# Set-up of a one-core transformer kernel: four token transfers, normalisations shared with ScalarE, eight part slots, stores that run past a block's end

## The chip, the cores and the metric

The kernel runs on one core of one Trainium2 chip. The metric is the device time of one execution in microseconds (us); the time of a kernel is the median of its runs. The core has TensorE (PE: matmuls; its weight loads are listed apart as PEld), VectorE (DVE), ScalarE (ACT), GpSimd (POOL) and SyncE (SP), which here only issues DMA transfers. SBUF is the working memory, PSUM takes what TensorE writes.

## The reference

The input is x, 4 batches of 1024 tokens of 128 features. It is normalised per token, and two branches are added to it: a causal attention with 16 heads of 8 features whose q and k are normalised over all 128 features, and a stack of six layers of windowed attention and gated feed-forward.

```python
def _layernorm(t, scale):                      # in the attention branch
    mu = jnp.mean(t, axis=-1, keepdims=True)
    var = jnp.var(t, axis=-1, keepdims=True)
    return (t - mu) * jax.lax.rsqrt(var + LN_EPS) * scale
qkv = jnp.einsum('bsd,de->bse', x, W_qkv)
q, k, v = jnp.split(qkv, 3, axis=-1)
q, k = _layernorm(q, q_scale), _layernorm(k, k_scale)
scores = jnp.einsum('bshd,bthd->bhst', q / jnp.sqrt(Hd), k)      # causal mask, softmax, times v, W_out
...
for i in range(DEPTH):                         # DEPTH = 6
    x = attn_layer(shift_tokens(x), ...) + x
    x = ffn_layer(shift_tokens(x), ...) + x
...
xn = _layernorm(x, axis=-1)
return x + _L0_attn_ref(xn, ...) + _L0_ffn_ref(xn, ...)
```

## The kernel before

The program is a row of blocks. At the end of a block all five engines meet (in the rows these meetings show as the branch lines L87 and L192), so a block starts when the last engine of the block before is done.

**Block 1, `prepare`.** SP loads all tokens with one transfer (`xtok`, L106), then the identity matrix (`ident`, L107) and the attention's weights. DVE waits for tokens and identity together, takes statistics of 32 chunks of 128 tokens (L119, L122), computes 1/sqrt(variance) in small steps and writes the normalised tokens (L128); PE transposes them (L138) and ACT copies them to `xb` (L147).

**Block 2, the first half of `attention`.** First, PE projects each chunk to q, k, v (L244), ACT copies these out of the bank (L297, L298), DVE takes statistics of q and k (L261, L264) and their 1/sqrt(variance). Meanwhile POOL clears the buffers of the attention (L320 to L326). Then come 16 *turns* (`N_TURNS`), q and k in alternation, each for 512 tokens: DVE normalises four 128x128 pieces in place (L276), PE transposes them into one PSUM bank (L252), ACT scales the bank into an f32 buffer `full` (L306) and rounds that to bf16, the first part (L308); DVE subtracts the part from `full` (`rest`, L284), ACT rounds the rest to bf16, the second part (L312), POOL subtracts again for the third (L332), and SP stores the three parts to DRAM (L223, 384 KB). Each turn uses one of four slots of `full`, `parts` and `rest`. Three bf16 parts stand for one f32 number.

From turn 5 on (`FIRST_BACK`), SP also issues loads of the first *stack*: `load_stack` (L189) reads parts of q and k of batch 0 back, into eight partitions each, 64 KB a transfer; nine calls of two transfers fill the stack of one group of four heads. At the block's end SP waits until every store has landed (L234, L235).

**Block 3, the second half of `attention`.** SP first issues the 54 loads for the stacks of groups 1 to 3 of batch 0. PE waits for the stack of group 0 and computes row maxima of scores (L482, L485, into a ring of three banks that DVE reduces, L669) for group 0, then (step 1) maxima for group 1 beside the scores of group 0 (L506), and so on. POOL copies `xb` to `xa` first (L653, L655). After attention the six layers follow in `windowed` (lines over 840), and `finish` adds and stores.

Of the kernel before, what the change touches and what calls it, by code (L numbers as in the profile page):

```python
# [20 lines left out]
ALU = mybir.AluOpType  # L21
# [3 lines left out]
P = 128  # L25
B, S, D = 4, 1024, 128
# [58 lines left out]
def prepare(nc, t):  # L85

    with ExitStack() as ctx:  # L87
# [7 lines left out]
        x_loaded = ctx.enter_context(nc.semaphore("pre_x_loaded"))  # L95
# [9 lines left out]
        def _(sp):  # L105
            sp.dma_start(t.xtok[:], t.x.rearrange("b (c p) d -> p (b c) d", p=P)).then_inc(x_loaded, 16)  # L106
            sp.dma_start(t.ident[:], t.ident_d).then_inc(x_loaded, 16)  # L107
# [5 lines left out]
            sp.wait_ge(x_loaded, 32)  # L113
# [18 lines left out]
        def _(pe):  # L132
            for n in range(CHUNKS // 4):
# [21 lines left out]
def attention(nc, t):  # L155
# [6 lines left out]
    with ExitStack() as ctx:  # L162
# [17 lines left out]
        FIRST_BACK = 5  # L180
# [11 lines left out]
        with ExitStack() as pre:  # L192
# [3 lines left out]
            def psem(name):  # L196
# [8 lines left out]
            SLOTS = 4  # L205
            full = [psb(f"full{n}", [P, 512]) for n in range(SLOTS)]
            parts = [psb(f"parts{n}", [P, 3, 512], BF16) for n in range(SLOTS)]
            rest = [psb(f"rest{n}", [P, 512]) for n in range(SLOTS)]
# [3 lines left out]
            turned, scaled, rested, parted, last_part = (psem("turned"), psem("scaled"), psem("rested"), psem("parted"),  # L212
                                                         psem("last_part"))
            stored = [psem(f"stored{n}") for n in range(SLOTS)]
# [4 lines left out]
            def _(sp):  # L219
                for n in range(N_TURNS):  # L220
# [5 lines left out]
                    if n == FIRST_BACK:  # L226
                        sp.wait_ge(filled, 1)
                        for m in range(SLOTS):
                            sp.wait_ge(stored[m], 16)
                    if n >= FIRST_BACK:  # L230
                        for part in range(9):
                            if FIRST_BACK + part * (N_TURNS - FIRST_BACK) // 9 == n:
                                load_stack(sp, 0, 0, part // 3, part % 3)
# [22 lines left out]
            def _(dve):  # L256
# [13 lines left out]
                nc.vector.tensor_scalar(cols[:, 0:1], cols[:, 0:1], float(AHD) ** -0.5, None, ALU.mult).then_inc(cols_ready, 1)  # L270
# [1605 lines left out]
```

## Time and profile before

| | us |
|---|---|
| median of 3 runs | 3897.81 (3894.65 to 3899.23) |
| the profiled execution | 3900.27 |
| its span (first to last instruction) | 3898.5 |
| busy in the span: PE / DVE / ACT / POOL | 3697.8 / 3220.9 / 2893.9 / 3065.0 |

The profiled execution took 2.5 us more than the median and its span is 1.8 us shorter than its own time. All starts in the rows count from the span's first instruction. Busy times of TensorE overlap, since matmuls are pipelined; the granted clock is given as a share of 2.4 GHz.

### The profile page before, as it was taken

How to read it: one execution, taken by the hardware profiler on the slowest of the kernel's cores; microseconds unless marked ns; L12 is line 12 of the kernel's file. 1: busy time of each engine (PE TensorE's matmuls, PEld its weight loads, DVE VectorE, ACT ScalarE, POOL GpSimd, SP SyncE). 2: the span in 40 equal slices, each digit the busy share in tenths (PEclk: the TensorE clock that was granted, in tenths of full speed). 3: DMA queues.
4: the chain of work that ended last, by engine and by line, in shares of the span. 5: the costliest groups of instructions: out<-in, count | busy, mean ns of one | idle time of the engine just before them, and what ended most of it. 6: DMA issues, size and time to landing. Idle time of an engine off the chain costs nothing. (4 is left out here: it accounts for less than half of the span.)

```text
span 3898.5 us, 173964 instructions
## 1 busy us (share of the span) xinstructions
PE 3697.8 (95%) x65792; PEld 2516.8 (65%) x65792; DVE 3220.9 (83%) x6438; ACT 2893.9 (74%) x5873; POOL 3065.0 (79%) x3927
## 2 busy tenths in 40 slices
PE   4899997899999999999999999999999999999997
PEld 2344443577777777777777777777777777777775
DVE  7787884788888888888888888888888888888885
ACT  5466665677777777777777777777777777777774
POOL 4211111889999999999999999999999999999993
PEclk7799998999999999999999999999999999999998
DMA  2422211222222322223222232222232222222222
GB/s 78 75 38 38 38 26 34 80 67 65 65 65 70 87 63 63 64 63 91 64 64 65 65 85 72 65 65 65 65 91 62 64 63 63 74 64 65 65 66 56
DMA packets 176134, 250.64 MB, mean 64 GB/s; under 512 B 46726, under 2 KB 65796, under 8 KB 175108
## 3 DMA queue, kind: packets, MB, share of 16 engines
q1 hardware_dynamic: 176004, 248.94, 26.1%
q8 instruction: 77, 1.26, 0.1%
q14 instruction: 53, 0.43, 0.0%
HBM read 39.08 MB, written 8.39 MB: 12 GB/s over the span
## 5 line engine op out<-in xcount | busy, mean ns | idle before, releaser
L1075 PE MATMUL w_ring<-w_wqkv,w_xs 128*128 (+1 forms) x2304 | 1155.5, 604 | 23.3 <-DMA w_scales<-in_L_ffn_k_scale 19.1
L1466 POOL TENSOR_TENSOR w_qr<-w_raw,w_tc 128x512 f32<-128x512 f32 x384 | 490.4, 1277 | 163.9 <-PE w_ring L1095 157.3
L1480 POOL TENSOR_TENSOR w_qr<-w_qr,w_qrot 128x512 f32<-128x512 f32 x384 | 573.1, 1492 | 0.0
L1075 PEld LDWEIGHTS w_ring<-w_wqkv,w_xs 128*128 128x128 f32 x2304 | 378.2, 191 | 189.3 <-issue 161.1
L1473 POOL TENSOR_TENSOR w_qrot<-w_raw,w_tc 128x512 f32<-128x512 f32 x384 | 486.3, 1278 | 0.0
L1151 PEld LDWEIGHTS w_ring<-w_pts,w_vw 64*64 64x64 f32 x24576 | 378.4, 135 | 96.2 <-issue 96.2
L669 DVE TENSOR_REDUCE a_row_max<-a_ring 128x1 f32<-128x512 f32 (+3 forms) x608 | 361.4, 655 | 87.1 <-PE a_ring L485 62.3
L1266 ACT ACTIVATE w_ksq<-w_ring 128x512 f32<-128x512 f32 x384 | 229.5, 598 | 273.1 <-PE w_ring L1075 273.1
L598 ACT ACTIVATE a_probs<-a_wide 128x512 f32<-128x512 f32 (+1 forms) x608 | 313.8, 582 | 157.3 <-PE a_wide L506 154.7
L638 POOL TENSOR_SCALAR_AFFINE_SELECT a_probs<-a_probs 128x512 f32<-128x512 f32 x128 | 81.6, 638 | 437.2 <-ACT a_probs L598 437.2
L1151 PE MATMUL w_ring<-w_pts,w_vw 64*64 64x32 f32 x24576 | 400.1, 220 | 7.1 <-issue 5.5
L1488 POOL TENSOR_TENSOR w_qr<-w_qr,w_rn 128x512 f32<-128x512 f32 x384 | 398.0, 1047 | 0.0
L1496 POOL TENSOR_TENSOR w_kr<-w_kr,w_rn 128x512 f32<-128x512 f32 x384 | 397.3, 1046 | 0.0
L1165 PEld LDWEIGHTS w_ring<-w_ot,w_wo 128*128 128x128 f32 x3072 | 365.1, 192 | 47.6 <-issue 42.9
L1165 PE MATMUL w_ring<-w_ot,w_wo 128*128 128x128 f32 x3072 | 374.5, 275 | 1.6 <-ACT w_ot L1352 1.2
L1610 DVE TENSOR_TENSOR w_kr<-w_ring,w_turn 128x512 f32<-128x512 f32 x384 | 264.3, 688 | 132.5 <-PE w_ring L1085 132.3
L1595 DVE TENSOR_TENSOR w_turn<-w_ring,w_tc 128x512 f32<-128x512 f32 x384 | 264.7, 689 | 130.5 <-ACT w_ksq L1266 105.2
L1642 DVE TENSOR_TENSOR w_p<-w_p,w_rinv 128x512 f32<-128x512 f32 x384 | 310.1, 827 | 3.0
L1118 PEld LDWEIGHTS w_ring<-w_kt,w_qt 64*32 64x32 f32 x24576 | 254.0, 105 | 88.6 <-issue 88.5
L1345 ACT COPY w_pts<-w_ring 128x512 f32<-128x512 f32 x384 | 215.1, 586 | 127.4 <-PE w_ring L1130 127.3
L1273 ACT ACTIVATE w_qsq<-w_ring 128x512 f32<-128x512 f32 x384 | 230.8, 601 | 101.5 <-PE w_ring L1075 100.4
L1616 DVE TENSOR_REDUCE w_mx<-w_ring 128x8 f32<-128x512 f32 x384 | 247.5, 686 | 58.7 <-PE w_ring L1118 48.3
(158 smaller groups left out, 8649.8 us busy)
## 6 DMA issues: line engine op xcount, KB each, us to landing
w_vw<-w_v SPq DMA_DIRECT2D x1152, 128.0 KB, 2.3
w_vw<-w_v SPq DMA_DIRECT2D x768, 64.0 KB, 2.0
a_q_stack<-q_parts SPq DMA_DIRECT2D x144, 64.0 KB
a_k_stack<-k_parts SPq DMA_DIRECT2D x144, 64.0 KB
w_wqkv<-in_L_ffn_Wqkv SPq DMA_DIRECT2D x6, 1536.0 KB, 6.0
q_parts<-ap_parts SPq DMA_DIRECT2D x8, 384.0 KB, 3.5
k_parts<-ap_parts SPq DMA_DIRECT2D x8, 384.0 KB, 3.4
w_wo<-in_L_ffn_Wo SPq DMA_DIRECT2D x12, 256.0 KB, 3.2
```

The costliest lines, as they stand in the source:

```text
L598: nc.scalar.activation(probs[kc % 2][:, h0:h0 + heads, lo:hi], src, ACT.Exp).then_inc(exp_done, 1)
L669: nc.vector.tensor_reduce(dst, src, AX.X, ALU.max).then_inc(r_done, 1)
L1075: nc.tensor.matmul(bank(what, i, u)[:], xs[u][:], rhs, start=True, stop=True).then_inc(done, 1)
L1151: mm = nc.tensor.matmul(out[HD * e:HD * (e + 1), P * n + BAND * w:P * n + BAND * (w + 1)], vw[u][keys, w, at:at + HD], pts[e][keys, n, BAN ...
L1165: mm = nc.tensor.matmul(bank("wo", 0, u)[:, 0:P], wo[:, n, :], ot[n // 4][:, (n % 4) * P:(n % 4 + 1) * P], start=(n == 0), stop=(n == 7))
L1466: nc.gpsimd.tensor_tensor(by_head(qr[i][:]), by_head(raw[i][:]), wide(table(u, Q_COS)), ALU.mult).then_inc(q_straight[i], 1)
L1473: nc.gpsimd.tensor_tensor(halves(qrot[i][:]), swapped(raw[i][:]), split_table(u, Q_SIN), ALU.mult).then_inc(q_rotated[i], 1)
L1480: nc.gpsimd.tensor_tensor(qr[i][:], qr[i][:], qrot[i][:], ALU.add).then_inc(q_added[i], 1)
L1488: nc.gpsimd.tensor_tensor(by_head(qr[i][:]), by_head(qr[i][:]), factor, ALU.mult).then_inc(q_normal[i], 1)
L1496: nc.gpsimd.tensor_tensor(by_head(kr[i][:]), by_head(kr[i][:]), factor, ALU.mult).then_inc(k_normal[i], 1)
L1595: nc.vector.tensor_tensor(halves(turn[i][:]), swapped(bank("k", i, u)[:]), split_table(u, K_SIN), ALU.mult).then_inc(k_turned_half[i], 1)
L1642: nc.vector.tensor_tensor(p[u][e][:], p[u][e][:], per_head(rinv[:, 8 * e:8 * e + 8]), ALU.mult).then_inc(divided[e], 1)
```

## The change

Four things change in blocks 1 and 2, and one wait moves to block 3. The diff is cut to these.

1. The tokens are loaded with four transfers, one for each batch (8 chunks), with a semaphore each; DVE waits for a batch before its first chunk. The identity has its own semaphore, for which PE waits.
2. In a turn DVE normalises one of the four pieces, ACT the other three, as `rstd * x + shift` with a new small tile `shift = -mean * rstd`. ACT does so two turns ahead.
3. `full` is gone: ACT writes the first part (bf16, scaled) straight from the bank, and DVE computes the rest from the bank too. A bank is free for PE when the rest is done (before: when `full` was written).
4. There are eight slots of parts and three of rests. The nine loads of the first stack are issued after turns 5, 6, 7, 8, 9, 9, 10, 10, 11 (before: 5, 6, 7, 8, 9, 11, 12, 13, 14).
5. SP no longer waits for the stores at the end of block 2, but at the start of block 3, ahead of the 54 loads.

```diff
-            sp.dma_start(t.xtok[:], t.x.rearrange("b (c p) d -> p (b c) d", p=P)).then_inc(x_loaded, 16)
-            sp.dma_start(t.ident[:], t.ident_d).then_inc(x_loaded, 16)
+            for b in range(B):
+                some = slice(b * (S // P), (b + 1) * (S // P))
+                sp.dma_start(t.xtok[:, some, :], t.x[b].rearrange("(c p) d -> p c d", p=P)).then_inc(x_loaded[b], 16)
+            sp.dma_start(t.ident[:], t.ident_d).then_inc(ident_loaded, 16)
...
-            dve.wait_ge(x_loaded, 32)
             for c in range(CHUNKS):
+                if c % (S // P) == 0:
+                    dve.wait_ge(x_loaded[c // (S // P)], 16)
...
+        STORED_FIRST = 4
+        LOADS_AFTER = (5, 6, 7, 8, 9, 9, 10, 10, 11)
+        SLOTS = 8
...
-                for n in range(SLOTS):                                   # SP, end of block 2
-                    sp.wait_ge(stored[n], 16 * (N_TURNS // SLOTS))
...
-                        pe.wait_ge(scaled, n - 3)
-                    pe.wait_ge(normal, 4 * n + 4)
+                        pe.wait_ge(rested, n - 3)
+                    pe.wait_ge(normal, n + 1)
+                    pe.wait_ge(act_normal, 3 * n + 3)
...
+                nc.vector.scalar_tensor_tensor(shift[:], mean_var[:, :, 0], -1.0, rstd[:], ALU.mult, ALU.mult).then_inc(shifts_ready, 1)
                 for n in range(N_TURNS + 2):
                     if n < N_TURNS:
-                        for k in range(4):
+                        for k in range(1):
...
-                        if unit >= SLOTS:
-                            dve.wait_ge(last_part, unit - SLOTS + 1)
-                        nc.vector.tensor_tensor(rest[s][:], full[s][:], parts[s][:, 0, :], ALU.subtract).then_inc(rested, 1)
+                        if unit >= RESTS:
+                            dve.wait_ge(last_part, unit - RESTS + 1)
+                        nc.vector.scalar_tensor_tensor(rest[unit % RESTS][:], bank[unit % 4][:], cols[:, unit % 2:unit % 2 + 1],
+                                                       parts[unit % SLOTS][:, 0, :], ALU.mult, ALU.subtract).then_inc(rested, 1)
...
+                def normalise(n):                                        # ACT
+                    for k in range(1, 4):
+                        c, w = 4 * (n // 2) + k, n % 2
+                        m = 2 * c + w
+                        nc.scalar.activation(qk[:, w, c, :], qk[:, w, c, :], ACT.Identity, bias=shift[:, m:m + 1],
+                                             scale=rstd[:, m:m + 1]).then_inc(act_normal, 1)
...
+                normalise(0)
+                normalise(1)
                 for n in range(N_TURNS):
...
-                        act.wait_ge(rested, n - SLOTS + 1)
-                        act.wait_ge(stored[s], 16 * (n // SLOTS))
-                    nc.scalar.activation(full[s][:], bank[n % 4][:], ACT.Copy, scale=cols[:, n % 2:n % 2 + 1]).then_inc(scaled, 1)
-                    act.wait_ge(scaled, n + 1)
-                    nc.scalar.copy(parts[s][:, 0, :], full[s][:]).then_inc(parted, 1)
+                        act.wait_ge(stored[n % SLOTS], 16 * (n // SLOTS))
+                    nc.scalar.activation(parts[n % SLOTS][:, 0, :], bank[n % 4][:], ACT.Copy, scale=cols[:, n % 2:n % 2 + 1]).then_inc(parted, 1)
+                    if n + 2 < N_TURNS:
+                        normalise(n + 2)
                     if n >= 1:
...
+                        second_part(n - 1)
+                second_part(N_TURNS - 1)
...
         @block.sync                                                       # block 3
         def _(sp):
+            for n in range(SLOTS):
+                sp.wait_ge(stored[n], 16 * (N_TURNS // SLOTS))
             for hg in range(1, GROUPS):
```

On ACT, in the turns, two turns of before read as follows (`ap_bank` is the PSUM bank of transposed pieces, `a_cols` the scales; the name in brackets is what the instruction waits for):

```order
L306 ACTIVATE ap_full<-ap_bank,a_cols 128x512 [waits ap_stored0,ap_rested,ap_turned]
L308 CAST ap_parts<-ap_full 128x512 [waits ap_scaled]
L312 CAST ap_parts<-ap_rest 128x512 [waits ap_rested]
L306 ACTIVATE ap_full<-ap_bank,a_cols 128x512 [waits ap_stored1,ap_rested,ap_turned]
L308 CAST ap_parts<-ap_full 128x512 [waits ap_scaled]
L312 CAST ap_parts<-ap_rest 128x512 [waits ap_rested]
```

The same place in the changed kernel, two turns and the last two, where nothing is left to normalise:

```order
L324 ACTIVATE ap_parts<-ap_bank,a_cols 128x512 [waits a_stored5,ap_turned]
L309 ACTIVATE ap_qk<-ap_qk,ap_shift,ap_rstd 128x128 x3
L314 CAST ap_parts<-ap_rest 128x512 [waits ap_rested]
L324 ACTIVATE ap_parts<-ap_bank,a_cols 128x512 [waits a_stored6,ap_turned]
L314 CAST ap_parts<-ap_rest 128x512 [waits ap_rested]
L324 ACTIVATE ap_parts<-ap_bank,a_cols 128x512 [waits a_stored7,ap_turned]
L314 CAST ap_parts<-ap_rest 128x512 [waits ap_rested] x2
```

Of three large instructions one is gone, three small ones have come between the two that are left, and the wait of ACT for its own result has gone. On DVE, at the start of the turns, before:

```order
L270 TENSOR_SCALAR a_cols<-a_cols 128x1
L276 TENSOR_SCALAR ap_qk<-ap_qk,ap_mean_var,ap_rstd 128x128 x12
L284 TENSOR_TENSOR ap_rest<-ap_full,ap_parts 128x512
L276 TENSOR_SCALAR ap_qk<-ap_qk,ap_mean_var,ap_rstd 128x128 x4
L284 TENSOR_TENSOR ap_rest<-ap_full,ap_parts 128x512
```

and in the changed kernel:

```order
L275 TENSOR_SCALAR a_cols<-a_cols 128x1
L276 SCALAR_TENSOR_TENSOR ap_shift<-ap_mean_var,ap_rstd 128x64
L282 TENSOR_SCALAR ap_qk<-ap_qk,ap_mean_var,ap_rstd 128x128 x3
L289 SCALAR_TENSOR_TENSOR ap_rest<-ap_bank,a_cols,ap_parts 128x512
L282 TENSOR_SCALAR ap_qk<-ap_qk,ap_mean_var,ap_rstd 128x128
L289 SCALAR_TENSOR_TENSOR ap_rest<-ap_bank,a_cols,ap_parts 128x512
```

One normalisation stands between two rests where four stood, and the rest reads the bank. On SP, around the end of block 2 (a branch of `L192` or `L200` is the end of the block), before:

```order
L223 DMA k_parts<-ap_parts 128x3x512 [waits ap_last_part]
L192 UNCONDITIONAL_BRANCH [waits ap_stored2,ap_stored3,ap_stored1,ap_stored0]
L454 UNCONDITIONAL_BRANCH [waits barrier_Pool_Activation_PE_DVE_SP_release]
L189 DMA a_q_stack<-q_parts 8x4x1024
```

and in the changed kernel:

```order
L230 DMA k_parts<-ap_parts 128x3x512 [waits ap_last_part]
L200 UNCONDITIONAL_BRANCH
L469 UNCONDITIONAL_BRANCH [waits barrier_Pool_Activation_PE_DVE_SP_release]
L197 DMA a_q_stack<-q_parts 8x4x1024 [waits a_stored4,a_stored5,a_stored3,a_stored6,a_stored2,a_stored7,a_stored1,a_stored0]
```

The wait for the stores has moved across the border, onto the first of the 54 loads.

## Rows read from the trace of the kernel before

**Rows 1.** The turns: us, busy PE, PEld, DVE, ACT, POOL, granted clock, DMA share, GB/s

```profile
62.70:105.60 42.90, 17.23 (x64) 11.44 (x64) 38.68 (x83) 30.19 (x48) 18.92 (x16) 0.50 0.52 153
```

**Rows 2.** Timeline of block 1: start, duration, engine, line

```profile
0.88 0.90 SPq L106 DMA_DIRECT2D xtok<-in_L_attn_x  x1
11.25 6.29 DVE L119 BATCH_NORM_STATS2 pre_stats<-xtok 128x6 f32<-128x128 f32 x32 [11.25 <-DMA ident<-const_ident]
```

**Rows 3.** DMA issue of the tokens: KB of a row's piece, us to landing

```profile
xtok<-in_L_attn_x SPq DMA_DIRECT2D x1, 0.5 KB, 10.0
```

**Rows 4.** Timeline of the turns on all engines: the first, and one in the middle

```profile
62.67 0.15 DVE L270 TENSOR_SCALAR a_cols<-a_cols 128x1 f32<-128x1 f32 x1
65.18 0.69 ACT L306 ACTIVATE ap_full<-ap_bank,a_cols 128x512 f32<-128x512 f32 x1 [10.39 <-PE ap_bank L252]
...
76.72 0.68 DVE L284 TENSOR_TENSOR ap_rest<-ap_full,ap_parts 128x512 f32<-128x512 f32 x1
77.32 2.05 DVE L276 TENSOR_SCALAR ap_qk<-ap_qk,ap_mean_var,ap_rstd 128x128 f32<-128x128 f32 x4
77.43 0.62 ACT L312 CAST ap_parts<-ap_rest 128x512 bf16<-128x512 f32 x1 [0.61 <-DVE ap_rest L284]
78.07 0.69 ACT L306 ACTIVATE ap_full<-ap_bank,a_cols 128x512 f32<-128x512 f32 x1
78.13 1.17 POOL L332 TENSOR_TENSOR ap_parts<-ap_rest,ap_parts 128x512 bf16<-128x512 f32 x1 [1.41 <-ACT ap_parts L312]
79.30 0.68 DVE L284 TENSOR_TENSOR ap_rest<-ap_full,ap_parts 128x512 f32<-128x512 f32 x1
```

**Rows 5.** DVE's normalisations: ns min/median/max

```profile
L276 DVE TENSOR_SCALAR ap_qk<-ap_qk,ap_mean_var,ap_rstd x64: 331/336/1319, 62.7 to 98.7; 128x128 f32<-128x128 f32 x64
```

**Rows 6.** Copies of ACT by shape: busy us, mean ns

```profile
L297 ACT COPY ap_qk<-ap_bank 128x256 f32<-128x256 f32 x32 | 11.9, 373 | 3.7 <-PE ap_bank L244 0.5
L298 ACT COPY a_v_all<-ap_bank 128x128 f32<-128x128 f32 x32 | 8.7, 271 | 0.0
```

**Rows 7.** ACT's timeline around 2011 and 67 us, for start-to-start times

```profile
2011.59 0.57 ACT L1379 ACTIVATE w_xnf<-w_ring,w_vecs 128x256 f32<-128x256 f32 x1
2012.04 0.60 ACT L1291 COPY w_v<-w_ring 128x512 f32<-128x512 f32 x1
...
67.66 0.61 ACT L312 CAST ap_parts<-ap_rest 128x512 bf16<-128x512 f32 x1
68.18 0.68 ACT L306 ACTIVATE ap_full<-ap_bank,a_cols 128x512 f32<-128x512 f32 x1
```

**Rows 8.** Timeline of the end of block 2 and the start of block 3

```profile
101.29 0.69 ACT L306 ACTIVATE ap_full<-ap_bank,a_cols 128x512 f32<-128x512 f32 x1
103.22 2.27 POOL L332 TENSOR_TENSOR ap_parts<-ap_rest,ap_parts 128x512 bf16<-128x512 f32 x2 [0.72 <-ACT ap_parts L312]
105.62 0.41 SPq L223 DMA_DIRECT2D k_parts<-ap_parts  x1
111.78 0.27 PE L482 MATMUL a_ring<-a_k_stack,a_q_stack 96*128 96x128 bf16 x1 [10.53 <-PEq L192]
133.62 0.26 PE L482 MATMUL a_ring<-a_k_stack,a_q_stack 96*128 96x128 bf16 x1
```

**Rows 9.** Waits of SP's queue, 100 to 115 us: total us, times, longest

```profile
SPq L235 <- DMA q_parts<-ap_parts: 3.0, 1, 3.0
SPq L235 <- DMA k_parts<-ap_parts: 2.2, 1, 2.2
```

**Rows 10.** Stretches as in rows 1: DMA in the late turns, and at the start of block 3

```profile
104.00:108.00 4.00, 0.00 (x0) 0.00 (x0) 0.00 (x0) 0.01 (x1) 1.49 (x2) 0.50 0.92 263
112.00:120.00 8.00, 7.46 (x36) 3.45 (x33) 7.17 (x13) 0.00 (x0) 7.71 (x4) 0.62 0.48 70
120.00:128.00 8.00, 7.58 (x29) 2.37 (x28) 8.00 (x15) 0.00 (x0) 0.00 (x0) 0.60 0.54 74
```

More of the change, by code:

```diff
@@ L94, in prepare @@
         turned = [ctx.enter_context(nc.psum_tensor(f"pre_turned{i}", [P, 512], F32)) for i in range(2)]
-        x_loaded = ctx.enter_context(nc.semaphore("pre_x_loaded"))
+        x_loaded = [ctx.enter_context(nc.semaphore(f"pre_x_loaded{b}")) for b in range(B)]
+        ident_loaded = ctx.enter_context(nc.semaphore("pre_ident_loaded"))
         stats_done = ctx.enter_context(nc.semaphore("pre_stats_done"))
@@ L179, in attention @@
         stacked = [sem(f"stacked{n}") for n in range(GROUPS)]
-        FIRST_BACK = 5
+        STORED_FIRST = 4
+        LOADS_AFTER = (5, 6, 7, 8, 9, 9, 10, 10, 11)
+        SLOTS = 8
+        stored = [sem(f"stored{n}") for n in range(SLOTS)]
         TWO_ONES = struct.unpack("<f", struct.pack("<I", 0x3F803F80))[0]
@@ L204, in attention @@
             half = psb("half", [P, 2 * CHUNKS])
-            SLOTS = 4
-            full = [psb(f"full{n}", [P, 512]) for n in range(SLOTS)]
+            shift = psb("shift", [P, 2 * CHUNKS])
+            RESTS = 3
             parts = [psb(f"parts{n}", [P, 3, 512], BF16) for n in range(SLOTS)]
-            rest = [psb(f"rest{n}", [P, 512]) for n in range(SLOTS)]
+            rest = [psb(f"rest{n}", [P, 512]) for n in range(RESTS)]
             bank = [pre.enter_context(nc.psum_tensor(f"ap_bank{n}", [P, 512], F32)) for n in range(4)]
@@ L211, in attention @@
             link, normal, cols_ready, filled = psem("link"), psem("normal"), psem("cols_ready"), psem("filled")
-            turned, scaled, rested, parted, last_part = (psem("turned"), psem("scaled"), psem("rested"), psem("parted"),
-                                                         psem("last_part"))
-            stored = [psem(f"stored{n}") for n in range(SLOTS)]
+            turned, rested, parted, last_part = psem("turned"), psem("rested"), psem("parted"), psem("last_part")
+            shifts_ready, act_normal = psem("shifts_ready"), psem("act_normal")
             LOADED = 16 * 5
@@ L224, in _ @@
                                  ).then_inc(stored[n % SLOTS], 16)
-                    if n == FIRST_BACK:
+                    if n == LOADS_AFTER[0]:
                         sp.wait_ge(filled, 1)
-                        for m in range(SLOTS):
+                        for m in range(STORED_FIRST):
                             sp.wait_ge(stored[m], 16)
[L230 to L233, printed above, removed]
-                for n in range(SLOTS):
-                    sp.wait_ge(stored[n], 16 * (N_TURNS // SLOTS))
+                    for part in range(9):
+                        if LOADS_AFTER[part] == n:
+                            load_stack(sp, 0, 0, part // 3, part % 3)
             @block.tensor
@@ L331, in _ @@
                     pool.wait_ge(parted, min(2 * n + 3, 2 * N_TURNS))
-                    nc.gpsimd.tensor_tensor(parts[s][:, 2, :], rest[s][:], parts[s][:, 1, :], ALU.subtract
+                    nc.gpsimd.tensor_tensor(parts[s][:, 2, :], rest[n % RESTS][:], parts[s][:, 1, :], ALU.subtract
                                             ).then_inc(last_part, 1)
```

14 lines of the change are left out of this document (6 added, 8 removed).

## The prediction, made before the changed kernel ran

> **What bounds the kernel now.** I read the page first, for the span, and then only the first 140 us: the change touches nothing after the first loads of block 3, and blocks follow each other with a meeting of all engines, so what the set-up saves is saved in full unless block 3 gives it back. In the timeline of block 1 the reader is to see that SP issues the token transfer at 0.88 us and that no engine that needs tokens works until 11.25, when DVE takes all 32 statistics in 6.29 us [rows 2]. The token transfer had landed 10.0 us after its issue, at 10.9 [rows 3]; the wait ended with the identity, 0.35 later.
>
> The turns (62.7 to 105.6) are next. No engine is full there: PE 17.2, ACT 30.2, POOL 18.9 of 42.9 us, and DVE's 38.7 is inflated [rows 1]. One turn shows why. From one rest to the next there are 79.30 - 76.72 = 2.58 us, and they are a chain: rest (0.68), ACT's rounding of it (L312, from 77.43, 0.62), POOL's subtraction (78.13, 1.17), the next rest at 79.30, exactly at POOL's end [rows 4]. The next rest doesn't need POOL's result. It stands behind the fourth normalisation of DVE, and of these the longest took 1319 ns where the median took 336 [rows 5]: the four together run from 77.32 to 79.37, past POOL's end, although four of 0.26 would be done at 78.4. So a normalisation that meets POOL's subtraction waits for all of it. The turns are bound by the sum rest + rounding + POOL, not by an engine.
>
> The Trainium skill, "SBUF — State Buffer", on the port pair that VectorE and GpSimd share, has the same: a VectorE instruction in a 2-port mode (tensor_scalar can be one) or with two SBUF inputs and a GpSimd one exclude each other for a whole instruction. The trace agrees for L276. By that rule the new rest, with one input in PSUM, is free of POOL.
>
> The last part: SP issues the last store at 105.62 and is done with the issue at 106.03; it then waits 3.0 + 2.2 us for stores [rows 9], and PE's first matmul of block 3 is at 111.78 [rows 8]. All engines wait these 5.7 us.
>
> **The change part by part.** All times are on the clock of the execution shown (3900.27, span 3898.5), and the difference is put on the median, 3897.81, since it is a difference within the set-up. First *the tokens*. The data rate stays what it is, so the last quarter still lands at about 10.9; the quarters arrive some 2 us apart, and DVE needs 6.29/4 = 1.57 for each, so it keeps pace. The last eight statistics start at 10.9 and not at 11.25 + 4.72 = 15.97. That takes **5.0 us** off, and since DVE's chain is the path to the end of block 1, everything after it moves. Identity and weights land long before PE and ACT need them. Bounds: 0.3, if the four transfers end together; 5.1 at most.
>
> *The tile `shift`* is one more DVE instruction of some 0.2 us before ACT can begin; its cover is nothing, it is on the path.
>
> *A turn on ACT.* Each instruction's row is longer than its start-to-start time: L312 is 0.61 long and L306 follows after 0.52 [rows 7]. So I use start-to-start times when nothing is waited for. The conversion from the bank: 0.69 [rows 4] less 0.10 is 0.59. The second part: 0.52. The three normalisations are of a kind that isn't in the set-up: scale and bias both from tiles, 128 columns. The nearest row is L1379, the same function with both from tiles and 256 columns: 2011.59 to 2012.04 is 0.45 [rows 7]; 128 columns less are 373 - 271 = 102 ns less [rows 6], which gives 0.35, and I take 0.37, since L1379 reads PSUM and these read SBUF. From below: a copy of 128 columns without tiles, 0.27 less 0.10 = 0.17 [rows 6]; from above: L1379 whole, 0.45. Three are 1.11, and a turn of ACT is 0.59 + 1.11 + 0.52 = **2.22 us**. From turn 8 on, one more wait (for a slot's store): L306 with three waits follows L312 after 78.07 - 77.43 = 0.64 [rows 4], with one after 0.52, so 0.06 a wait.
>
> ACT bounds the turn if the others are shorter. PE and POOL have 17.2/16 = 1.1 and 1.17 a turn. DVE has one normalisation (0.26) and one rest (0.68 as now; not in the trace with a bank and a scale, but L284's length is that of 512 elements). Its rest of turn n follows ACT's conversion at 0.6 of ACT's turn, and its normalisation comes at about 1.3, when POOL, which starts at the end of ACT's turn and takes 1.17, is done. Even one full wait for POOL makes 2.1, under 2.22. ACT normalises two turns ahead, so the transposes are ready. What was the chain is off the path: rests need ACT only.
>
> Here a rule speaks against the change. The Trainium skill, "ScalarE: Activation LUTs", Rules for kernel authors, sends multiplications and additions to VectorE. Its figures (186 ns + 0.833 a column, 93 for each pointer operand, 93 overlap) make a normalisation of ScalarE 0.39, and the turn 2.27 instead of 2.22, 0.7 us later in all. The rows bear the rule out one by one, 0.26 on DVE against some 0.37, and it would hold if an engine's work bounded the turn; here a chain does.
>
> The sum of the turns: ACT starts at 63.0; six normalisations take 2.2, and the first transposes are read at 63.0 + 1.1 + 1.2 (from the last of turn 0's pieces to L306, as before: 65.18 less 62.74 + 4 x 0.26) = 65.3, say 65.4 against 65.18. Turn 0 is 0.59 + 1.11 = 1.70 (no second part), turns 1 to 13 are 13 x 2.22 = 28.9, six waits 0.4, turn 14 (nothing left to normalise) 1.1. The last conversion starts at 97.5, where it started at 101.29 [rows 8]. From there to POOL's end it was 105.49 - 101.29 = 4.2; now 0.65 + 0.7 + 0.65 + 1.17 + 0.2 of gaps = 3.4, one rounding less. POOL ends at 100.9, not 105.49: **4.6 us**.
>
> *The border.* Then SP issues the last store from 101.05 to 101.45, and all engines meet: from the end of SP's wait (106.03 + 5.2 = 111.25) to the first matmul it took 0.5. Block 3 starts at 101.95, not 111.78: of these 9.8 us, 4.6 are the turns and **5.2** the wait.
>
> *What that wait turns into.* Behind it on SP now stand the 54 loads. The last store lands 5.6 us after its issue, at 106.7. Group 1 needs 18 of them, 18 x 64 KB = 1.18 MB; at 70 GB/s to 120 and 74 after [rows 10] they were done at 120 + 0.62/0.074 = 128.4, 16.6 after their first issue; now at 123.3. PE first uses that stack 133.62 - 111.78 = 21.8 us after the block's start [rows 8], now at 123.8. The load is hidden by half a microsecond where it was hidden by 5.2. This is what is late next: each microsecond that the last store takes more is then one more for everything. Eight slots only remove a wait of ACT for landings; at 5.6 us to landing and four slots it would have had 4 x 2.2 less the 3.4 us from conversion to store, which is near enough that I count neither gain nor loss.
>
> Sum: 5.0 + 4.6 + 5.2 = 14.8; 3897.8 - 14.8 = **3883.0 us**, 0.38% less.
>
> **The rivals.**
> *ScalarE's normalisations are cheaper*, 0.17 each: 0.6 a turn, 14 x 0.6 = 8.4 us. Against it: L1379, whose length shows that tiles cost. Part of it would come back through the queue, about 3: 3878. Dearer, 0.45: 14 x 0.24 = 3.4 more, 3886.5.
> *The DMA queue falls behind.* Turns 5 to 11 now carry seven stores (2.75 MB) and all 18 loads (1.18 MB) in 7 x 2.22 = 15.5 us: 253 GB/s. The most that a stretch shows is 263 at a share of 0.92 [rows 10]. It is near full, then four turns bring stores alone. If it is 3 us behind at the end, group 1 comes 2.5 late: 3885.5; if 6, 3888.5.
> *The four token transfers end together.* Then only 0.3 is won there: 3887.7. For it: all use the same 16 engines. Against it: they are issued in order by one queue.
> *Slower: ACT loads its function table at each switch* between the scaled copy and the identity function with bias. A load takes 1.28 us in this trace where ACT does load one (before L147). Two a turn in 14 turns are 36 us, less the 14.8: 3919. It decides from 18 such loads on (1.28 x 18 = 23 = 14.8 and the 7.8 that count as slower). Against it: L1379 stands between a copy and an exponential without one, and the instruction order shows none in the turns. The Trainium skill, "ScalarE: Activation LUTs", Table sets, says that identity and copy are in every set; by that it can't happen.
>
> **How the numbers follow.** A measurement of this kernel can tell about 0.2%, 7.8 us, from no change: 3890.0 is the border. Forecast as summed (3880 to 3886) 0.58; cheaper normalisations 0.09; dearer 0.08; queue behind 0.15; tokens together 0.07; slower by the tables 0.01, by something that I don't see 0.02. Only the last ones, and a queue or tokens case with a second miss, stay above 3890: faster 0.89, same 0.09, slower 0.02. The range goes from the cheap case, 3877.5, to a queue 6 us behind together with dearer normalisations, 3891.
>
> **What would show it.** DVE's first statistics near 5 us, and the last near 12.4; no normalisation of DVE over 0.4 us; start-to-start of the conversions on ACT 2.2 (they are 2.58); no idle time of ACT in the turns; the block's first matmul near 97 (101.95 less 5.0); the last store landing 5 to 6 us after its issue, and PE not waiting for the stack of group 1 at 119. The turns wrong: a period set by another engine, or ACT waiting for rests. The border wrong: PE idle before step 1, with SP's wait for stores ahead of it. The granted clock is 0.50 in the turns and 0.5 to 0.6 in the first 25 us of block 3 [rows 1, 10]; if it rose at another point than before, block 3 would differ by a microsecond or two either way, and I count nothing for it.

## The result, and the profile after

| | before | after |
|---|---|---|
| median of 18 runs each, us | 3899.00 (3894.65 to 3901.24) | 3889.31 (3885.32 to 3894.35) |
| ratio, 95% interval | | 0.9978 [0.9971, 0.9985] |
| the profiled execution, us | 3900.27 | 3889.99 |
| its span, us | 3898.5 | 3888.3 |

The changed kernel is faster by 8.6 us (0.22%; the interval is 5.8 to 11.3 us); the medians lie 9.7 apart, the profiled executions 10.3. The forecast 3883.0 asked for 14.8. The time lies in the range, and about 5 us of the gain are missing.

**Block 1**, from the timeline of the kernel after (start, duration, engine, line), beside [rows 2]:

```profile
0.82 4.43 SPq L109 DMA_DIRECT2D xtok<-in_L_attn_x  x4
5.39 1.65 DVE L123 BATCH_NORM_STATS2 pre_stats<-xtok 128x6 f32<-128x128 f32 x8 [5.39 <-DMA xtok<-in_L_attn_x]
7.19 1.64 DVE L123 BATCH_NORM_STATS2 pre_stats<-xtok 128x6 f32<-128x128 f32 x8 [0.16 <-DMA xtok<-in_L_attn_x]
9.00 1.64 DVE L123 BATCH_NORM_STATS2 pre_stats<-xtok 128x6 f32<-128x128 f32 x8 [0.17 <-DMA xtok<-in_L_attn_x]
10.80 1.64 DVE L123 BATCH_NORM_STATS2 pre_stats<-xtok 128x6 f32<-128x128 f32 x8 [0.16 <-DMA xtok<-in_L_attn_x]
12.36 1.28 DVE L126 BATCH_NORM_AGGREGATE pre_mean_var<-pre_stats 128x2 f32<-128x6 f32 x18
```

In the kernel before, the same next step of DVE started at 17.44:

```profile
17.44 2.21 DVE L122 BATCH_NORM_AGGREGATE pre_mean_var<-pre_stats 128x2 f32<-128x6 f32 x32
```

The quarters arrive 1.8 us apart, and DVE waits 0.16 us for each: it keeps pace with the transfer, and the last byte comes when it came before.

**The turns**, the timeline around turn 7, beside [rows 4], and then the two kinds of normalisation by length, beside [rows 5]:

```profile
73.06 0.69 ACT L324 ACTIVATE ap_parts<-ap_bank,a_cols 128x512 bf16<-128x512 f32 x1
73.25 1.16 POOL L347 TENSOR_TENSOR ap_parts<-ap_rest,ap_parts 128x512 bf16<-128x512 f32 x1 [1.09 <-ACT ap_parts L314]
73.65 1.26 ACT L309 ACTIVATE ap_qk<-ap_qk,ap_shift,ap_rstd 128x128 f32<-128x128 f32 x3
73.79 0.75 DVE L289 SCALAR_TENSOR_TENSOR ap_rest<-ap_bank,a_cols,ap_parts 128x512 f32<-128x512 f32 x1 [1.24 <-ACT ap_parts L324]
74.45 0.34 DVE L282 TENSOR_SCALAR ap_qk<-ap_qk,ap_mean_var,ap_rstd 128x128 f32<-128x128 f32 x1
74.80 0.61 ACT L314 CAST ap_parts<-ap_rest 128x512 bf16<-128x512 f32 x1
75.31 0.69 ACT L324 ACTIVATE ap_parts<-ap_bank,a_cols 128x512 bf16<-128x512 f32 x1
```

```profile
L309 ACT ACTIVATE ap_qk<-ap_qk,ap_shift,ap_rstd x48: 478/490/521, 57.6 to 90.1; 128x128 f32<-128x128 f32 x48
L282 DVE TENSOR_SCALAR ap_qk<-ap_qk,ap_mean_var,ap_rstd x16: 335/338/343, 57.4 to 87.9; 128x128 f32<-128x128 f32 x16
```

ACT is never idle: conversion to conversion is 75.31 - 73.06 = 2.25 us. DVE now waits for ACT (1.24 us before the rest), and no normalisation of DVE takes over 0.343 us: none meets POOL.

**The border and block 3**, timeline of the kernel after, beside [rows 8]:

```profile
91.13 0.51 SPq L197 DMA_DIRECT2D a_k_stack<-k_parts  x1
92.11 0.72 ACT L324 ACTIVATE ap_parts<-ap_bank,a_cols 128x512 bf16<-128x512 f32 x1
95.75 0.37 SPq L230 DMA_DIRECT2D k_parts<-ap_parts  x1
96.55 3.60 POOL L670 COPY xa<-xb 64x4101 f32<-64x4101 f32 x1 [0.83 <-POOLq L200]
97.42 0.29 PE L499 MATMUL a_ring<-a_k_stack,a_q_stack 96*128 96x128 bf16 x1 [5.55 <-DMA a_k_stack<-k_parts]
101.31 0.31 SPq L197 DMA_DIRECT2D a_q_stack<-q_parts  x1
121.77 0.29 PE L499 MATMUL a_ring<-a_k_stack,a_q_stack 96*128 96x128 bf16 x1 [2.47 <-DMA a_k_stack<-k_parts]
122.84 1.97 DVE L686 TENSOR_REDUCE a_row_max<-a_ring 128x4 f32<-128x512 f32 x3 [1.19 <-PE a_ring L502]
```

POOL starts block 3 at 96.55, but PE only at 97.42: it waits 0.87 us for the stack of group 0, whose last load was issued at 91.13. A second wait stands at 121.77, where PE has been idle for 2.47 us, for the stack of group 1, whose loads SP could issue only from 101.31 on, after the last store had landed.

### The profile page after: what moved, and what is told of

Its sections match the earlier page's. It is cut to its first block and busy times, and to the rows that moved or that the text cites. A ratio compares the mean times of both kernels' runs of the same rounds, so it can differ in the third digit from the quotient of the medians.

```text
span 3888.3 us, 173953 instructions
## 1 busy us (share of the span) xinstructions
PE 3694.3 (95%) x65792; PEld 2515.0 (65%) x65792; DVE 3197.7 (82%) x6391; ACT 2900.0 (75%) x5905; POOL 3065.7 (79%) x3927
```

## Experiments

The first four take the change apart, the next four vary the turns and the loads, and the last four ask how far one execution differs from another. Each was timed beside the kernel before on its own chip (medians 3901.47 to 3901.72 us there, 3899.00 in the result above), so gains are to be compared, not times. This table has the starts that I use below, read in the timeline of each trace (us): block 2's first matmul, ACT's last conversion of a bank, POOL's and PE's first instruction of block 3, DVE's first row maximum of step 1, and a late row maximum of DVE (T), near the end of attention.

| kernel | block 2 | last conv. | POOL | PE | step 1 | T |
|---|---|---|---|---|---|---|
| before | 33.34 | 101.29 | 111.77 | 111.78 | 135.83 | 590.96 |
| before, again | 32.98 | 100.94 | 111.51 | 111.53 | 135.60 | 589.24 |
| after | 27.85 | 92.11 | 96.55 | 97.42 | 122.84 | 577.66 |
| after, again | 27.77 | 92.02 | 96.46 | 97.38 | 123.78 | 577.49 |
| tokens alone | 27.63 | 95.58 | 105.91 | 105.92 | 130.00 | 583.83 |
| border alone | 33.42 | 101.37 | 106.52 | 111.23 | 135.31 | 590.50 |
| turns alone | 33.46 | 97.69 | 107.29 | 107.31 | 131.38 | 585.15 |
| wait behind | 27.85 | 92.19 | 96.64 | 97.43 | 121.53 | 577.36 |
| two and two | 28.00 | 86.45 | 91.61 | 93.88 | 120.45 | 574.62 |
| four on DVE | 27.31 | 94.70 | 99.07 | 99.08 | 124.48 | 580.25 |
| four on DVE, again | 28.25 | 95.64 | 99.99 | 100.01 | 124.98 | 581.56 |
| early, behind | 27.65 | 91.90 | 96.54 | 96.56 | 120.62 | 574.89 |
| two and two, early, behind | 28.09 | 86.66 | 94.35 | 94.37 | 118.41 | 571.73 |
| the same, again | 27.18 | 85.69 | 93.50 | 93.58 | 117.64 | 572.05 |

### The tokens alone

The kernel before, with the four token transfers of the change (the first hunk of its diff) and nothing else.

> The kernel before with the four token transfers alone (and PE's wait for the identity). Theory one (parts add up, and what the set-up saves is saved unless a load is late in block 3): the last statistics of block 1 end 5.1 us earlier, block 2 starts 5.5 earlier, nothing else moves against that, block 3 and its step 1 start 5.5 earlier, and the time falls by 5 to 5.5 us. Theory two (the layers after attention give back a part of whatever the set-up saves, about a quarter): block 3 starts 5.5 earlier, but the time falls by 3.5 to 4.

Measured: 3896.13 us against 3901.54, ratio 0.9987 [0.9978, 0.9996]; block 3 starts 5.9 us earlier. The term of 5.0 holds, within the noise. Whether the later layers give back a quarter of such a gain, the second theory, this can't tell: the time fell by 5.4 us, with an interval from 1.6 to 8.6.

### The border alone

The kernel before, with the wait for the stores moved to block 3.

```diff
@@ end of block 2
-                for n in range(SLOTS):
-                    sp.wait_ge(stored[n], 16 * (N_TURNS // SLOTS))
@@ block 3, ahead of the 54 loads
+            for n in range(SLOTS):
+                sp.wait_ge(stored[n], 16 * (N_TURNS // SLOTS))
```

> The kernel before with the wait for the stores moved from the end of block 2 to the start of block 3, alone. Theory one: POOL starts block 3 some 5.2 us earlier, near 106.5. The loads of group 1 start no earlier than before (111.7), so they end near 128.5 to 130, and step 1, which could start at 128.4, starts there or up to 2 us later. PE's first matmul may wait for the stack of group 0, whose last load is issued at 105.3, until 109 to 110: then 2 to 3 us of the 5.2 are lost at once. The time falls by 2 to 4 us. Rival (the wait is saved in full, as predicted for the whole change): it falls by 5.

Measured: 3900.61 us, ratio 0.9997 [0.9988, 1.0006]. In its timeline the block does start earlier, and nothing comes of it:

```profile
105.35 0.30 SPq L191 DMA_DIRECT2D a_k_stack<-k_parts  x1
105.69 0.41 SPq L223 DMA_DIRECT2D k_parts<-ap_parts  x1
106.52 3.60 POOL L653 COPY xa<-xb 64x4101 f32<-64x4101 f32 x1 [0.96 <-POOLq L194]
...
111.23 0.29 PE L482 MATMUL a_ring<-a_k_stack,a_q_stack 96*128 96x128 bf16 x1 [9.90 <-DMA a_k_stack<-k_parts]
```

POOL starts 5.25 us earlier than in the kernel before, PE 0.55. I had expected PE at 109 to 110 and 2 to 4 us of gain; both were too hopeful. With the loads of before the last one is issued at 105.35, behind turn 14, and PE now waits for it, until 5.9 us after its issue, where all engines waited for the stores. The wait was hiding the stack's own arrival. So the moved wait needs the loads' earlier places (after turns 9, 9, 10, 10, 11) to be worth anything like 5.2 us.

### The turns alone

The changed kernel, with one token transfer and with the wait back at the end of block 2.

```diff
@@ end of block 2
+                for n in range(SLOTS):
+                    sp.wait_ge(stored[n], 16 * (N_TURNS // SLOTS))
@@ block 3, ahead of the 54 loads
-            for n in range(SLOTS):
-                sp.wait_ge(stored[n], 16 * (N_TURNS // SLOTS))
```

> The changed kernel without the four token transfers and with the wait for the stores back at the end of block 2: the turns alone, with eight slots and earlier loads of the first stack. Theory one: start-to-start of the conversions on ACT is 2.25 us instead of 2.58, POOL's last subtraction ends 4.3 us earlier, block 3 starts 4.3 to 4.8 earlier, no stack is late (PE waits for none), and the time falls by 4 to 5. Theory two: it falls by 3 or less, lost after attention.

Measured: 3896.36 us, ratio 0.9991 [0.9982, 1.0]; PE starts block 3 4.5 us earlier, with no stack late. The last conversion is at 97.69, where the prediction had 97.5 on this clock. In block 3's start the three parts alone make 5.9 + 0.5 + 4.5 = 10.9, together 14.4. The 3.5 between are what the border gains only beside the new turns, which hold the early loads; no run moves the loads alone, so that it is these loads, and not the shorter turns, is read from the stack for which PE waits above, and not shown by itself.

### The wait behind group 1's loads

The changed kernel; SP waits for the stores after the 18 loads of group 1 instead of ahead of them (these read batch 0 alone, whose stores had landed long before).

```diff
-            for n in range(SLOTS):
-                sp.wait_ge(stored[n], 16 * (N_TURNS // SLOTS))
             for hg in range(1, GROUPS):
                 for a in range(3):
                     for j in range(3):
                         load_stack(sp, 0, hg, a, j)
+                if hg == 1:
+                    for n in range(SLOTS):
+                        sp.wait_ge(stored[n], 16 * (N_TURNS // SLOTS))
```

> The changed kernel, but SP issues the 18 loads of group 1 at the start of block 3 and waits for the stores only then. Theory one (that wait is what makes the stack of group 1 late, by 1.3 us at step 1): the loads start near 96.5 instead of 101.3, queue behind the last stores, and end 2 to 4 us earlier; DVE has no idle time of 1.2 us before its first reduction of step 1; step 1 is 1.3 us earlier against the block's start; PE's wait for group 0 at the block's start stays. Time 1 to 1.5 us under the changed kernel, 10 to 12 under the kernel before. Rival (the queue's rate bounds group 1, not the start of its loads): no change against the changed kernel.

Measured: 3890.37 us, ratio 0.9971 [0.9962, 0.998]. Step 1 starts 121.53 - 97.43 = 24.1 us after the block, as before (135.83 - 111.78 = 24.05); in the changed kernel it was 25.4. The timeline of PE has no wait there:

```profile
119.03 0.31 PE L503 MATMUL a_ring<-a_mask_qk,a_ident_bf 128*128 128x128 bf16 x1
119.31 0.27 PE L500 MATMUL a_ring<-a_k_stack,a_q_stack 96*128 96x128 bf16 x1
```

So the wait cost 1.3 us at step 1 in that profile of the changed kernel (2.3 in its second). The whole time can't show so little: 0.3 us of it are left at T, but from step 1 to T the changed kernel differs from itself by 1.1 us and the kernel before by 1.5; and the gain of 11.2 us over the kernel before, against the changed kernel's 9.7, has an interval that overlaps it. And the loads ran at another rate. These are stretches of the kernel after, and then of this one (us, busy PE, PEld, DVE, ACT, POOL, granted clock, DMA share, GB/s):

```profile
104.00:112.00 8.00, 6.69 (x27) 2.34 (x27) 8.00 (x15) 0.00 (x0) 0.62 (x2) 0.74 0.56 67
112.00:120.00 8.00, 7.30 (x21) 1.51 (x21) 8.00 (x15) 0.00 (x0) 0.00 (x0) 0.50 0.54 66
```

```profile
104.00:112.00 8.00, 7.49 (x27) 2.62 (x27) 8.00 (x15) 0.00 (x0) 0.70 (x2) 0.56 0.54 153
112.00:120.00 8.00, 8.00 (x28) 2.27 (x29) 8.00 (x15) 0.00 (x0) 0.00 (x0) 0.50 0.53 184
```

The share of busy DMA engines is nearly the same, the data 2.3 and 2.8 times as much.

### Two normalisations on DVE, two on ACT

The changed kernel; the first loop is DVE's, the second ACT's, and PE's waits count accordingly.

```diff
-                        for k in range(1):
+                        for k in range(2):
-                    for k in range(1, 4):
+                    for k in range(2, 4):
```

> The changed kernel with two of the four normalisations on ACT and two on DVE (three and one in the changed kernel). Theory one (ACT's own work sets the turn; DVE's instructions are idle cover): a turn of ACT is 2.25 less one normalisation of 0.385, 1.86 us, and the last conversion starts 14 x 0.385 = 5.4 us earlier; DVE's two normalisations fit between the rest and POOL's next subtraction. But group 0's 18 loads took 19.4 us from the first issue to the last byte in the changed kernel, and their first can be issued only after turn 5: PE's first matmul of block 3 comes only 2 to 3.5 us earlier, with a wait of 2.5 to 4 us for that stack, and POOL starts the block 5.4 earlier. Group 1 comes 0 to 3 us late besides. Time 1 to 3 us under the changed kernel. Rival (the port lock bites again: a normalisation of DVE meets POOL): the turn stays at 2.2 or more and normalisations of over 1 us are seen.

Measured: 3889.71 us against 3901.72, ratio 0.9966 [0.9952, 0.9979]. Timeline of ACT and of DVE's two normalisations:

```profile
74.20 0.70 ACT L324 ACTIVATE ap_parts<-ap_bank,a_cols 128x512 bf16<-128x512 f32 x1
74.78 0.89 ACT L309 ACTIVATE ap_qk<-ap_qk,ap_shift,ap_rstd 128x128 f32<-128x128 f32 x2
...
75.61 0.60 DVE L282 TENSOR_SCALAR ap_qk<-ap_qk,ap_mean_var,ap_rstd 128x128 f32<-128x128 f32 x2
...
76.06 0.71 ACT L324 ACTIVATE ap_parts<-ap_bank,a_cols 128x512 bf16<-128x512 f32 x1
```

A turn is 76.06 - 74.20 = 1.86 us, 0.39 less than with three on ACT: one normalisation of ACT. The last conversion is 5.7 us earlier (15 times 0.39 is 5.8), POOL starts block 3 4.9 earlier, PE only 3.5: it waits for group 0's stack until 93.88. Step 1 comes 26.6 us after that, not 24.1. A faster turn runs into the two DMA waits. The gain over the kernel before is 12.0 us, not clear of the changed kernel's by its interval.

### All four on DVE

As above with `range(4)`, and none on ACT; parts still come straight from the bank, and the tokens and the border are as in the changed kernel. It has one execution on one chip and 11 on another.

> The changed kernel with all four normalisations back on DVE; everything else as changed (bank read directly, eight slots, one rounding of ACT less). Theory one (the turns of the kernel before were the chain rest, rounding, POOL, with DVE's last normalisation locked out by POOL): ACT has 0.59 + 0.51 = 1.1 of work a turn; DVE has 0.67 + 4 x 0.256 = 1.7, and its last normalisations meet POOL again, so that the chain is rest 0.7, rounding 0.6, POOL 1.17 and gaps, 2.5 us a turn, and DVE shows normalisations of up to 1.3 us. Rival (DVE's own work was the bound before, or the rounding that is gone was): the turn is 1.7 to 1.9 us and no normalisation is over 0.4 us.

> The kernel with all four normalisations on DVE, timed. Its profile had turns of 2.62 us (the chain of rest 0.74, rounding 0.62 and POOL 1.15, a DVE normalisation waiting up to 1.34 us), block 3 starting 1.7 us later than in the changed kernel and the attention ending 2.6 us later, but a total 1.2 us shorter. Theory one (that total was one execution's clock): the median of the timed runs is 1.7 to 2.6 us above the changed kernel's, about 9 less a gain of 2, that is 6 to 8 us under the kernel before, ratio 0.998 to 0.9985. Theory two (normalising on DVE gives something back later): a ratio of 0.997 or less, like that of the changed kernel or better.

Measured: 3888.8 us in the single execution; 3891.15 (median of 11) against 3901.47, ratio 0.9974 [0.9965, 0.9983]. From the timeline of the first, one turn, and DVE's normalisations by length:

```profile
75.65 2.04 DVE L282 TENSOR_SCALAR ap_qk<-ap_qk,ap_mean_var,ap_rstd 128x128 f32<-128x128 f32 x4
75.76 0.62 ACT L314 CAST ap_parts<-ap_rest 128x512 bf16<-128x512 f32 x1 [1.36 <-DVE ap_rest L289]
76.34 0.69 ACT L324 ACTIVATE ap_parts<-ap_bank,a_cols 128x512 bf16<-128x512 f32 x1
76.45 1.15 POOL L347 TENSOR_TENSOR ap_parts<-ap_rest,ap_parts 128x512 bf16<-128x512 f32 x1 [1.47 <-ACT ap_parts L314]
77.61 0.74 DVE L289 SCALAR_TENSOR_TENSOR ap_rest<-ap_bank,a_cols,ap_parts 128x512 f32<-128x512 f32 x1
```

```profile
L282 DVE TENSOR_SCALAR ap_qk<-ap_qk,ap_mean_var,ap_rstd x64: 329/336/1337, 56.8 to 92.2; 128x128 f32<-128x128 f32 x64
```

This is the chain of before with the new instructions: the next rest starts 0.01 us after POOL's end, one normalisation takes up to 1.34 us, and the turn is 2.62, no shorter than the 2.58 of before. The gone `full` shortens no turn; only behind the last conversion does it help, where POOL is done 3.55 us later instead of 4.20. The split of the normalisations makes the turn short. The rule that VectorE and GpSimd exclude each other (the Trainium skill, "SBUF — State Buffer", Who interferes with whom) is borne out again by the 1337 ns. Block 3 starts 1.7 us (2.6 in the second profile) behind the changed kernel's. Counted from block 2's first matmul, both profiles have POOL's start at 71.8 and the changed kernel has it at 68.7, and PE's at 71.8 and 69.6: the split is worth 3.1 us at POOL and, since PE waits for a stack in the changed kernel, only 2.2 at PE. The times don't show even that. The gain is 10.3 us here and 9.7 in the changed kernel, with intervals that overlap, and the middle of the ratio lies below the 0.998 to 0.9985 that I had expected. So that four on DVE is the slower kernel rests on the traces alone.

### Loads earlier, and the wait behind

The changed kernel with the wait behind group 1's loads, and group 0's loads after turns 5, 5, 6, 6, 7, 7, 8, 8, 9.

> The changed kernel with the nine loads of the first stack after turns 5, 5, 6, 6, 7, 7, 8, 8, 9 and SP's wait for the stores behind the 18 loads of group 1. Theory one (both waits of block 3 are stacks that land late): the stack of group 0 lands before the block starts, PE's first matmul is at 96.6 to 96.9 instead of 97.4, step 1 starts without a wait, 0.5 to 0.9 us earlier than with the wait moved alone. Rival (the load path of eight partitions is full from the first load on, so that earlier issue does nothing): PE's first matmul stays at 97.4. Time 1.5 to 2.5 us under the changed kernel.

Measured: 3889.97 us, ratio 0.9969 [0.9957, 0.9982]. PE starts block 3 at 96.56, with POOL (96.54), and step 1 is 24.1 us later. Both waits are gone, and step 1 comes 2.2 us earlier than in the changed kernel; T is 2.8 earlier. The median is 11.75 lower than that of the kernel before, again not clear of the changed kernel's 9.7.

### Both together

Two and two, the early loads, the wait behind; run twice, on two chips.

> Both together: two normalisations on ACT, the first stack's loads after turns 5, 5, 6, 6, 7, 7, 8, 8, 9, and the wait for the stores behind group 1's loads. Theory one: POOL starts block 3 near 91.2; group 0's loads, first issued near 75 and bound by their own rate, land at 93 to 94.5, so that PE's first matmul is 3 to 4 us earlier than in the changed kernel; step 1 has no wait. Time 3 to 5 us under the changed kernel, 13 to 15 under the kernel before. Rival (only the sum of the bytes of stores and loads counts, and it is the same): the gain over the changed kernel is under 1.5 us.

> The best version so far once more: two normalisations each on DVE and ACT, group 0's loads spread earlier, the wait for the last stores behind group 1's loads. Its first profile ended the attention 5.9 us before the changed kernel's, and its median was 18 us under the kernel before. Theory one (the set-up's gain is real, the rest was luck of the clock): 9.7 + 5.9 = 15 to 16 us under the kernel before, ratio 0.9955 to 0.9965. Theory two (the first result was luck as a whole): a ratio of 0.9975 or more.

Measured: 3883.47 against 3901.72, ratio 0.9952 [0.9939, 0.9966]; again, 3884.14 against 3901.47, ratio 0.9958 [0.9945, 0.9972]. It beats the kernel before by 18.3 and 17.3 us, and the changed kernel, when each is set against the kernel before on its chip, by 8.5 and 7.6 (by 5.2 to 5.8 in the bare medians; 5.6 to 5.9 at T). The first gain's interval begins at 13.3 us, clear of the changed kernel's 5.8 to 11.3; the second's begins at 10.9 and just touches it. In SP's timeline of the second, the last four stores are:

```profile
85.95 2.31 SPq L230 DMA_DIRECT2D q_parts<-ap_parts  x1
88.30 1.78 SPq L230 DMA_DIRECT2D k_parts<-ap_parts  x1
90.12 1.56 SPq L230 DMA_DIRECT2D q_parts<-ap_parts  x1
91.73 1.35 SPq L230 DMA_DIRECT2D k_parts<-ap_parts  x1
93.48 0.58 SPq L197 DMA_DIRECT2D a_q_stack<-q_parts  x1
```

An issue that took 0.4 us takes 1.4 to 2.3. At 1.86 us a turn the transfers are the next bound: SP's issues follow each other without a gap, and the block ends with the last of them, at 91.73 + 1.35 = 93.08. Here the prediction's rival of a queue that falls behind has come true, but not in the change.

### The same kernels again

The changed kernel and the kernel before, with nothing altered.

> The changed kernel a second time, nothing altered, to see what of its profile is the kernel's and what is one execution's. Theory one (what is missing behind block 3 is the execution's, not the change's): the set-up and block 3 come out as in the first profile within 0.3 us (block 2's first matmul 27.85, last conversion 92.11, PE's first matmul of block 3 97.42, step 1 of the attention 122.84), while the stretches of low granted clock behind it lie elsewhere or are other in number, and the time from the end of the attention (577.66 in the first profile) to the DVE instruction that stood at 988.56 differs from 410.9 by more than 1 us. Theory two (the change causes the loss): the clock falls at 476.5, 718.9 and 797.4 again and the 410.9 us repeat within 0.3.

> The kernel before a second time, nothing altered. Theory one: block 3 starts at 111.8 and the attention ends at 591.0 within 0.5 us as in the first profile, the time from there to the DVE instruction that stood at 999.71 is other than 408.75 by more than 1 us, and the granted clock falls at other places than 357.1, 490.2 and 732.5. Theory two: all of it repeats within 0.3 us, and then the 2 us that the changed kernel takes longer there belong to it.

Measured: 3889.88 us (3889.99 the first time) and 3904.32 (3900.27). Up to the start of block 3 both repeat within 0.4 us. Behind it they don't: step 1 of the changed kernel is 0.9 us later the second time. A reduction of DVE in the windowed part (a sum of squares, `w_ss`) stands at 999.71 and 1000.95 in the kernel before, at 988.56 and 989.68 in the changed one; from T to it are 408.8 and 411.7 us before, 410.9 and 412.2 after. One kernel differs from itself by 1.3 and 3.0 us there. These are stretches of the changed kernel (us, busy PE, PEld, DVE, ACT, POOL, granted clock, DMA share, GB/s), and from the timeline the matmul of PE behind one and the same gap in its work, for the first profile and then for the second:

```profile
470.00:485.00 15.00, 12.11 (x100) 5.17 (x102) 10.00 (x20) 8.74 (x16) 1.91 (x3) 0.89 0.03 6
...
790.00:803.00 13.00, 11.01 (x228) 7.64 (x230) 8.13 (x17) 7.60 (x15) 12.34 (x16) 0.87 0.13 34
640.00:740.00 100.00, 61.99 (x859) 37.69 (x860) 52.20 (x99) 44.04 (x94) 60.44 (x72) 0.85 0.32 94
...
795.94 0.35 PE L1135 MATMUL w_ring<-w_kt,w_qt 64*32 64x64 f32 x17 [2.00 <-issue]
```

```profile
470.00:485.00 15.00, 11.84 (x105) 5.16 (x106) 10.83 (x22) 9.65 (x17) 1.98 (x4) 1.00 0.07 11
...
790.00:803.00 13.00, 11.50 (x185) 8.61 (x184) 10.73 (x22) 9.87 (x19) 11.81 (x16) 1.00 0.29 74
640.00:740.00 100.00, 60.57 (x832) 36.65 (x828) 48.86 (x91) 41.06 (x86) 56.86 (x69) 0.80 0.31 89
...
798.70 0.35 PE L1135 MATMUL w_ring<-w_kt,w_qt 64*32 64x64 f32 x17 [1.45 <-issue]
```

In the first profile the clock fell for a moment from 2.4 to 1.2 GHz in both short stretches, in the second in neither. Both falls came within 1.5 us of the end of a gap of 2.0 us, in which PE stood idle without a releaser that the profile shows. Such a gap alone doesn't make a fall: before 477.42 the second profile has one of 2.44 us, and the clock stayed up. Ahead of the second fall the first profile leads the second by 3.3 us (one instruction of DVE stands at 785.56 and at 788.87), and between 640 and 740 it had more clock, 0.85 against 0.80; the longer gap and the fall near 797 take 2.2 of that back. Against the kernel before, that gap and that fall shrink the lead of the changed kernel from 13.4 us to 12.8 and then to 11.1, and neither came again.

## Why the prediction was right in its mechanism and 5 us off in size

**The tokens: right.** Predicted 5.0; DVE's next instruction after the statistics moved from 17.44 to 12.36, that is 5.1. Block 2 starts 5.5 us earlier (5.2 by the second profiles).

**The tile `shift` and the turns: right.** A turn was to be 0.59 + 3 x 0.37 + 0.52 = 2.22 and is 2.25; three normalisations take (74.80 - 73.65) = 1.15, so 0.385 each. The extra 0.06 a turn for stores' landings, 0.4 in the sum, didn't come: 2.25 is the period from turn 3 to turn 13. From block 2's start, the last conversion came 3.7 us earlier (3.8 predicted) and SP's last issue 4.4 (4.6 for POOL's end). All four on DVE shows that the chain through POOL was the reason, two and two that one normalisation of ACT is worth one each turn. The table loads, cheap or dear normalisations and the four transfers that end together are refuted by the rows above.

**The border: right at POOL, mis-sized at PE.** POOL's start of block 3 is 15.2 us earlier, 0.4 more than the sum. The step that failed is that "the wait" is worth **5.2** for PE too: it is worth 4.3, because PE then waits 0.87 us for group 0's stack. I had moved its last loads from turn 14 to turn 11 and never put their landing (issued at 91.13, used at 97.42) beside the new start. With the old places, in the kernel before, the term is 0.5, as the border alone shows.

**"The load is hidden by half a microsecond": wrong.** I had group 1's 18 loads done 16.6 us after their first issue, at the 70 and 74 GB/s of [rows 10]. PE gets the stack 121.77 - 101.31 = 20.5 us after that issue, where it needed it 18.0 after it (119.3 is where it stops). The rate is the smaller part of this: the windows after show 67 and 66 GB/s, at which 1.18 MB would take 17.9 us, still in time. But 20.5 us at that rate are 1.35 MB, some 0.17 more than group 1 has, and SP had issued only loads of the other groups behind them. The step that failed is that the stack is complete when as many bytes as it has were moved; why others were served before its last, no run shows. DVE still has maxima to reduce in these 2.5 us, so that 1.3 of them reach step 1 (25.4 us after the block's start, not 24.1), and 2.3 in the second profile (26.4). Both failures are one: a term that moves a point of use earlier has to be set against each transfer that it uses.

**What is left.** These two take 14.8 + 0.4 to about 13.0 at step 1 and 13.3 at T (11.8 by the second profiles). The medians are 9.7 apart. Between T and the sum of squares the changed kernel loses 2.2 us in the first pair of profiles, and these are the gap of PE and the fall of the clock near 797, which its second profile doesn't have; the second pair loses 0.5. The kernel before differs from itself by 3.0 there. The totals are 10.3 apart in the first pair and 14.4 in the second, so the lead at T is not kept in one and exceeded in the other. So 2 to 4 us of the lead at T are not in the medians, and no part of the change is shown to have cost them. Whether it shifts the later work onto more moments of low clock, or the medians' own interval (5.8 to 11.3; on other chips a gain of 11 to 12 for the two kernels that differ from it only in the loads and the wait) hides that little is lost, isn't settled. I had counted nothing for the clock with "a microsecond or two either way"; the same kernel differs by more.

**Luck.** That 3889.31 lies in the range owes something to luck. Its upper end, 3891, was priced with a queue 6 us behind and dearer normalisations, and neither came; the range had no term for a late stack of group 0 or for the 2 to 4 us that are left.

## What to carry to other kernels

A wait at a border often hides another that ends a little earlier: before it is counted as gain, list for each engine the next thing that it needs, and when that lands. Where two engines exclude each other (DVE and POOL here), moving cheap work to a third one shortens the turn even if the instruction itself is dearer (0.385 on ACT for 0.26 on DVE), and the largest move isn't the best: of the three splits tried, two and two has the shortest turn (2.62 with none on ACT, 2.25 with three, 1.86 with two). Where some transfers need none of the stores that a wait is for, issue them ahead of that wait in the same queue.

## What the hardware showed that I had not expected

**Loads issued behind a wait ran at half the rate or less.** The 18 loads of group 1, 1.18 MB, were the same in every kernel. Where SP had waited for the stores ahead of them, the stretches of 8 us between 104 and 128 that lie behind their first issue moved 59 to 77 GB/s (in all ten such profiles); where they stood right behind other transfers (the four profiles of kernels with the wait behind), those up to 120 moved 138 to 184, at a like share of busy DMA engines (0.48 to 0.56, and 0.44 to 0.54). So the same amount of data kept the DMA engines busy about two to three times as long. The block's own work is not the difference, since the loads of the kernel before and those of "the wait behind" both start with the block. Whether it is the pause, or the stores that still run beside the first loads, no experiment separates; but the difference outlasts the stores. In "the wait behind" SP, which asks for the stores after 18 loads (by 104 us), doesn't wait for any of them, and 184 GB/s are still moved between 112 and 120.

**The turns' end has more DMA rate than [rows 10] show.** I took 263 GB/s at a share of 0.92 for the most. In the kernel after the last stores moved at 350:

```profile
78.00:94.00 16.00, 6.91 (x26) 4.30 (x24) 7.39 (x15) 15.69 (x35) 9.45 (x9) 0.50 0.79 226
94.00:98.00 4.00, 0.58 (x6) 0.58 (x7) 0.00 (x0) 0.27 (x1) 3.17 (x3) 0.50 1.05 350
```
